# The second attention's softmax sums in four column groups of 32 over 256 columns, its inverse half as wide, its product in eight parts

## The chip, the cores and the metric

One of the eight cores of a Trainium2 chip runs the whole program. The metric is the device time of one execution in microseconds; lower is better. TensorE multiplies matrices, VectorE (DVE) and ScalarE (ACT) work element by element, GpSimd (POOL) does additions and masks, SyncE (SP) starts transfers. Each engine takes its instructions in order and waits for others by semaphores. SBUF and PSUM have 128 rows (partitions); PSUM has eight banks of 512 float32 columns, and matmuls write there.

## What is computed

Three times an attention and a feed-forward part gate each other; the residual stream x is 2048 tokens of 128 features in float32. The second layer, cut to what matters:

```python
K = einsum('bpd,ihd->biph', x, W_K); Q = ...; V = ...      # 16 heads of 64
scores = where(tril, einsum('biph,biqh->biqp', K, Q), -1e10)
attn = softmax(scores / sqrt(64), axis=-1)
z = einsum('biph,biqp->biqh', V, attn)
out = einsum('bqf,df->bqd', z_flat, W_O)
...
x = x + out * silu(moe(xn))
```

In the kernel the softmax is taken without its division: the weighted sums of values are formed from exp(score - maximum), the sums of these exponentials are formed beside them, and the product with the inverse of the sums comes last. The change is in this last step.

## The kernel before

The program is one list of items (`whole_order`); every engine's program walks the same list and emits what it has to do for each item, so the list is the order on every queue. The layers are called 0 to 3 in the code; three of them have a softmax over keys (0, 1, 3). "Second attention" is layer 1.

An attention takes 2 batches of 1024 tokens and 8 pairs of heads each, 16 pairs, and for each pair two chunks `c` of 512 queries. `attention_order` writes the items of one pair from a string of steps (`STEPS[1]`), in which the next pair's preparation is woven into the present one's work:

- `q`, `k`: three matmuls project queries or keys into a PSUM bank; ScalarE copies the rounded half (`qhi`, L1394), VectorE subtracts it for the low half and so empties the bank (`qlo`, L2090); SyncE copies the halves to where the scores want them (L1834, L1838).
- `max`: matmuls whose rows VectorE reduces to the largest score of each query (L2118 for whole blocks, L2129 with a mask, followed by a read of its accumulator). Two masked 128 and 256 column blocks of one head share a bank, which is free after the second.
- `score`, `pv`: scores, exponentials on ScalarE (L1450), and the weighted sums of values (`P<-pr,vt`), both heads of a pair in one bank, head 0 on rows 0 to 63, head 1 on 64 to 127.
- `add`: GpSimd adds the exponentials of a chunk over the blocks of keys into `acc` (128 rows, 2 heads, 512 queries).
- `close` (C in the steps): matmuls of `ones` with `acc` sum over the 128 rows and repeat the sum on every row of the head. Where `at_once` holds, which it does for all of layers 0 and 1 and the last pair of layer 3, two matmuls of 64 columns and 512 moving columns do it, one for each head (each gives two records in the trace). Elsewhere in layer 3 four matmuls of 32 columns and 256 moving columns do: group g on rows 32 g to 32 g + 31 has the sums of head g // 2 and queries 256 (g % 2) and on.
- `yinv`: ScalarE takes the logarithm (L1477) and the exponential of its negative (L1479) into `rd`.
- `div` (D in the steps): VectorE improves the inverse by one Newton step (L2184, L2185; the second one frees the closing's bank) and multiplies the bank of weighted sums by it into `z` (L2191), which frees that bank.
- `out`: after every second pair, 16 matmuls `P<-wo,z` of a chunk.

In `STEPS[1]` chunk 1 of the pair before is closed in the middle of the present pair's work, in the order C1, q0", D1, q1', q1", V1, v0, M1, M0: on VectorE the product D1 is followed by L2090 of the next queries (q1") and then by the maxima M1 and M0. Chunk 0 of the present pair is closed later in the order C0, V1, k1", R0, D0, M4, M7, V4, M8, O0, M9: on VectorE the product D0 is followed directly by maxima, M4 with whole blocks and M7 with four masked ones.

The four PSUM banks 2, 4, 5 and 6 (`aux`) go in turn to projections, closings, maxima, transposes and output matmuls (`Order.add`). A bank is written again when its `free` semaphore says that it has been read. The second matmul of M1 has the bank that q1 had, which L2090 frees; M9's two matmuls (or O0 and M9) have those that the third and fourth maximum of M7 free.

Of the kernel before, what the change touches and what calls it, by code (L numbers as in the profile page):

```python
# [10 lines left out]
ALU = mybir.AluOpType  # L11
AF = mybir.ActivationFunctionType
# [176 lines left out]
def at_once(L, b, p):  # L189

    return L != 3 or (b, p) == (1, 7)


def kts(L, c):
# [704 lines left out]
def tensor_program(nc, m, s, pl):  # L899
# [17 lines left out]
    def run(eng):  # L917
        phase = 0
        for item in od.items:
            kind, k = item[0], item[1:]  # L920
# [5 lines left out]
            if item in od.bank:  # L926
                b, uses, _ = od.bank[item][0]
                ps = m.bank[b]
            L = k[0] if k else None
# [5 lines left out]
            if kind == "xT":  # L935
                L, g = k
# [4 lines left out]
                for j in range(4):  # L941
                    t = P.transpose(ps[:, j * 128:j * 128 + 128], m.xf[:, 4 * g + j, :], m.ident[:])  # L942
                t.then_inc(s.full[b], 1)
            elif kind in ("q", "k"):
                a, bb, pp, c = m.A[L], k[1], k[2], k[3]
# [5 lines left out]
                cols = slice(pp * 128, pp * 128 + wide)  # L951
                if L == 0:
                    wh, wl = a.rq if kind == "q" else a.rk
                    mm3(ps[:], wh[:, cols], wl[:, cols], m.xh[:, tk], m.xl[:, tk], True, True).then_inc(s.full[b], 1)
                    b, uses, _ = od.bank[item][1]
# [3 lines left out]
            elif kind == "v":  # L959
                L, bb, n, o = k  # L960
                a = m.A[L]
# [4 lines left out]
                for i in range(two):  # L966
                    rows = slice(bb * 1024 + (two * n + i) * 128, bb * 1024 + (two * n + i) * 128 + 128)
                    t = mm3(ps[:, i * wv:i * wv + wv], m.xh[:, rows], m.xl[:, rows], a.wv[0][:, o:o + wv], a.wv[1][:, o:o + wv],
                            i == 0, i == two - 1)
                t.then_inc(s.full[b], 1)  # L970
            elif kind == "sn":
                a = m.A[3]
# [3 lines left out]
                for i in range(2):  # L976
                    at, tk = slice(16 - 16 * i, 112 - 16 * i), slice(1024 * k[1] + 512 * i, 1024 * k[1] + 512 * i + 512)
                    t = mm3(ps[0:96, :], a.U[:, at], a.Ul[:, at], m.xh[:, tk], m.xl[:, tk], i == 0, i == 1)
                t.then_inc(s.full[b], 1)
            elif kind in ("snt", "rt_q"):  # L980
                w.wait_ge(*pl.emptied(*(("sn",) + k if kind == "snt" else ("rt_p",) + k)))
                w.wait_ge(s.free[b], uses)
                for j in range(4):
                    t = P.transpose(ps[:, 32 * j:32 * j + 32], m.R[L].lt[j // 2][:, 128 * (j % 2):128 * (j % 2) + 128], m.ident[0:32, 0:32])
                t.then_inc(s.full[b], 1)
            elif kind == "max":
                L, bb, p, c, r, i, part = k
# [11 lines left out]
            elif kind == "rows":  # L999
                L, bb, p, c = k  # L1000
# [3 lines left out]
            elif kind == "score":  # L1004
                L, bb, p, c, kt = k
# [7 lines left out]
                for r in range(2):  # L1013
# [5 lines left out]
                    b, uses, _ = od.bank[item][r if wide > 256 else 0]  # L1019
# [7 lines left out]
                    t = mm(st, l2.bitcast(FR), a.qB[slot][:, qs[0], qs[1]].bitcast(FR), False, True)  # L1027
# [4 lines left out]
            elif kind == "pv":  # L1032
                L, bb, p, c, kt = k
                a, (slot, _) = m.A[L], pl.tile_slot(*k)
                b, uses, _ = od.bank["pv", L, bb, p, c, 0][0]
# [14 lines left out]
            elif kind == "close":  # L1050
# [3 lines left out]
                w.wait_ge(s.acc, pl.adds[k + (4 * c + 3,)])  # L1054
                w.wait_ge(s.free[b], uses)
                acc = a.acc[pl.chunk(*k) % 2]
                if at_once(*k[0:3]):
                    for r in range(2):
                        t = mm(ps[64 * r:64 * r + 64, :], m.ones[:], acc[:, r, :], True, True)
                else:  # L1060
                    for g in range(4):
                        t = mm(ps[32 * g:32 * g + 32, 0:256], m.ones[:, 0:32], acc[:, g // 2, 256 * (g % 2):256 * (g % 2) + 256],
                               True, True)
# [255 lines left out]
def scalar_program(nc, m, s, pl):  # L1319
# [4 lines left out]
    def run(eng):  # L1324
        phase = 0
        for item in od.items:
# [138 lines left out]
            elif kind == "yinv":  # L1465
# [8 lines left out]
                    w.wait_ge(*pl.weighed(*old))  # L1474
                elif old:
                    w.wait_ge(s.fold, 16 * od.nth("fold", *old))
                own.mark(S.activation(a.rd[:], m.bank[b][:], AF.Ln))  # L1477
                own.settle()
                S.activation(a.rd[:], a.rd[:], AF.Exp, scale=-1.0).then_inc(s.inv, 1)  # L1479
            elif kind == "rt_w":  # L1480
                L, = k
                w.wait_ge(s.rt_in, {0: 16 * 5, 1: 16 * 7, 3: 16 * 13}[L])
# [496 lines left out]
def vector_program(nc, m, s, pl):  # L1979
# [4 lines left out]
    def chain(ins):  # L1984

        own.mark(ins)
        own.settle()
# [8 lines left out]
    def run(eng):  # L1996
        phase = 0
        for item in od.items:
# [180 lines left out]
            elif kind == "div" and at_once(*k[0:3]):  # L2179
# [1 line left out]
                a, y, old = m.A[L], m.A[L].rd, pl.put_out(*k)  # L2181
                b, _, _ = od.bank[("close",) + k][0]
                w.wait_ge(s.inv, od.nth("yinv", *k))
                chain(V.scalar_tensor_tensor(out=m.bank[b][:], in0=m.bank[b][:], scalar=-1.0, in1=y[:], op0=ALU.mult, op1=ALU.mult))  # L2184
                V.scalar_tensor_tensor(out=y[:], in0=m.bank[b][:], scalar=2.0, in1=y[:], op0=ALU.add, op1=ALU.mult).then_inc(s.free[b], 1)  # L2185
                w.wait_ge(*pl.emptied("close", *k))
                b, _, _ = od.bank["pv", L, bb, p, c, 0][0]
                w.wait_ge(s.pv, od.nth("pv", L, bb, p, c, kts(L, c)[-1]))
                if old:
                    w.wait_ge(*pl.filled("out", *old))  # L2190
                V.tensor_tensor(a.z[pl.chunk(*k) % 4][:], m.bank[b][:], y[:], ALU.mult).then_inc(s.free[b], 1)  # L2191
            elif kind == "out":
                L, bb, p, c = k
                n0 = bb * 8 + c * 4
# [466 lines left out]
```

## Time and profile before

| | |
|---|---|
| median of 3 runs | 1986.06 us (1983.82 to 1986.65) |
| profiled execution | 1981.67 us, its span 1979.9 us |
| TensorE busy | 1832.5 us (93%), 10080 matmul records |
| VectorE busy | 1336.2 us (67%), 3765 instructions |
| GpSimd busy | 1239.3 us (63%) |
| ScalarE busy | 958.2 us (48%), 2008 instructions |
| chain that ended last | TensorE 61%, VectorE 13%, GpSimd 10%, issue 6%, ScalarE 3%, SyncE's queue 3%, transfers 3% |

Busy shares are means over stages. The second attention runs from about 650 to 1151 us of the span; the same page says TensorE's granted clock was full in nearly all of it. A matmul's end is modelled in the trace, so that neighbours overlap; what a matmul costs is read from its start to the next one's start. "Idle before, released by" in brackets names what ended an engine's wait.

### The profile page before, as it was taken

How to read it: one execution, taken by the hardware profiler on the slowest of the kernel's cores; microseconds unless marked ns; L12 is line 12 of the kernel's file. 1: busy time of each engine (PE TensorE's matmuls, PEld its weight loads, DVE VectorE, ACT ScalarE, POOL GpSimd, SP SyncE). 2: the span in 40 equal slices, each digit the busy share in tenths (PEclk: the TensorE clock that was granted, in tenths of full speed). 3: DMA queues.
4: the chain of work that ended last, by engine and by line, in shares of the span. 5: the costliest groups of instructions: out<-in, count | busy, mean ns of one | idle time of the engine just before them, and what ended most of it. 6: DMA issues, size and time to landing. Idle time of an engine off the chain costs nothing.

```text
span 1979.9 us, 31923 instructions
## 1 busy us (share of the span) xinstructions
PE 1832.5 (93%) x10080; PEld 1273.4 (64%) x10080; DVE 1336.2 (67%) x3765; ACT 958.2 (48%) x2008; POOL 1239.3 (63%) x1454
## 2 busy tenths in 40 slices
PE   5999999999896899999999999999889999988985
PEld 4566666666595566676766567787556666655564
DVE  8899888888344866666667446556677787764633
ACT  2544445455455455554555534546344545544543
POOL 1766788888654467767777710011367888789953
PEclk8999999999998899999999999999789999999997
DMA  5224243232153343543444220000313233323243
GB/s 151 68 66 114 65 104 92 71 70 62 48 180 92 89 102 76 117 93 86 102 95 98 66 89 22 1 13 1 85 41 72 61 72 78 71 67 85 62 126 97
DMA packets 138569, 155.96 MB, mean 79 GB/s; under 512 B 34480, under 2 KB 78800, under 8 KB 138144
## 3 DMA queue, kind: packets, MB, share of 16 engines
q1 hardware_dynamic: 134304, 145.80, 30.0%
q0 software_dynamic: 4096, 8.12, 1.3%
q8 instruction: 81, 1.33, 0.3%
q14 instruction: 88, 0.72, 0.1%
HBM read 47.96 MB, written 17.52 MB: 33 GB/s over the span
## 4 chain that ended last, share of the span: by engine, by line
PE 61%; DVE 13%; POOL 10%; issue 6%; ACT 3%; SPq 3%; DMA 3%; POOLq 0%; DVEq 0%; ACTq 0%
PE P L904 60%; POOL acc L1707 3%; POOL yd L1730 3%; DVE mx L2118 3%; SPq L1834 2%; DMA qA<-hq 2%; DVE P L2129 2%; POOL xg L1721 1%; POOL acc L1704 1%; POOL pr L1685 1%; ACT pr L1450 1%; PE P L1003 1%; POOL z L1713 1%; PE P L942 0%; DVE mx L2129 0%
## 5 line engine op out<-in xcount | busy, mean ns | idle before, releaser
L1707 POOL TENSOR_TENSOR acc<-acc,pr 128x512 f32<-128x512 f32 (+5 forms) x640 | 659.8, 1050 | 43.1 <-ACT pr L1450 18.2
L1450 ACT ACTIVATE pr<-P 128x512 f32<-128x512 f32 (+1 forms) x768 | 396.8, 568 | 327.9 <-PE P L904 285.1
L904 PE MATMUL P<-pr,vt 128*64 128x512 f32 (+3 forms) x2304 | 403.4, 491 | 5.0 <-POOL pr L1685 4.8
L904 PE MATMUL P<-qA,kA 128*128 128x512 f32 (+2 forms) x1024 | 389.1, 383 | 13.9 <-ACT pr L1450 13.1
L904 PE MATMUL P<-qB,kB 128*128 128x512 f32 (+2 forms) x1024 | 368.0, 365 | 0.0
L904 PE MATMUL P<-kA,qA 128*128 128x512 f32 (+2 forms) x1152 | 316.8, 377 | 32.8 <-DMA qA<-hq 11.5
L1685 POOL TENSOR_SCALAR_AFFINE_SELECT pr<-pr 128x256 f32<-128x256 f32 x384 | 156.7, 409 | 277.1 <-ACT pr L1450 218.4
L904 PEld LDWEIGHTS P<-pr,vt 128*64 128x64 f32 x2304 | 154.4, 137 | 226.3 <-issue 189.7
L2118 DVE TENSOR_REDUCE mx<-P 128x1 f32<-128x512 f32 x384 | 243.7, 684 | 35.9 <-PE P L904 33.8
L904 PEld LDWEIGHTS P<-kA,qA 128*128 128x128 f32 x1152 | 193.9, 196 | 98.6 <-issue 24.3
L904 PEld LDWEIGHTS P<-qA,kA 128*128 128x128 f32 x1024 | 195.1, 191 | 90.9 <-ACT pr L1450 45.6
L1704 POOL TENSOR_TENSOR acc<-pr,pr 128x512 f32<-128x512 f32 (+3 forms) x160 | 213.0, 1340 | 58.9 <-ACT pr L1450 58.7
L2129 DVE CUSTOM_DVE_ANT_0 P<-P,maskQ 128x128 f32<-128x128 f32 (+3 forms) x384 | 177.8, 522 | 58.3 <-PE P L904 56.7
L904 PEld LDWEIGHTS P<-qB,kB 128*128 128x128 f32 x1024 | 195.3, 191 | 21.7
L2129 DVE CUSTOM_DVE_ANT_0 P<-P,maskQ,mx 128x384 f32<-128x384 f32 (+3 forms) x384 | 191.2, 555 | 19.0 <-PE P L904 18.2
L1445 ACT ACTIVATE pr<-P 128x512 f32<-128x512 f32 x192 | 86.9, 488 | 87.7 <-PE P L904 80.2
L2184 DVE SCALAR_TENSOR_TENSOR P<-P,rd 128x512 f32<-128x512 f32 x66 | 46.1, 698 | 123.1 <-ACT rd L1479 122.9
L904 PE MATMUL P<-xh,weights 128*128 128x512 f32 (+1 forms) x336 | 110.3, 410 | 6.1 <-DVE mx L2129 2.7
L1730 POOL DMA_INDIRECT yd<-y,ni x64 | 64.0, 1000 | 80.1 <-DVE y L2415 65.0
L2129 DVE DVE_READ_ACCUMULATOR2_ANT mx<- 128x1 f32 x768 | 109.0, 142 | 0.0
L904 PE MATMUL P<-acc,ones 128*64 128x512 f32 (+1 forms) x504 | 92.3, 521 | 9.2 <-POOL acc L1707 6.5
L1740 POOL TENSOR_TENSOR sacc<-xf,bias 128x512 f32<-128x512 f32 x4 | 5.1, 1287 | 152.7 <-DVE bias L2531 152.7
(355 smaller groups left out, 2842.0 us busy)
## 6 DMA issues: line engine op xcount, KB each, us to landing
qA<-hq SPq DMA_DIRECT2D x384, 128.0 KB, 2.4
kA<-stage SPq DMA_DIRECT2D x158, 128.0 KB
qB<-qB SPq DMA_DIRECT2D x96, 128.0 KB, 2.4
kB<-stage SPq DMA_DIRECT2D x79, 128.0 KB
rb<-sum_share SPq DMA_DIRECT2D x60, 128.0 KB, 2.9
yd<-in_c_zero SPq DMA_DIRECT2D x32, 128.0 KB, 2.7
w<-in_L_W SPq DMA_DIRECT2D x16, 256.0 KB, 5.0
xg<-xg SPq DMA_DIRECT2D x24, 129.0 KB
```

The costliest lines, as they stand in the source:

```text
L904: return P.matmul(out, lhs, rhs, start=start, stop=stop)
L1003: P.transpose(ps[0:72, 0:128], m.A[L].mx[pl.chunk(*k) % 2][:], m.ident[:]).then_inc(s.full[b], 1)
L1445: S.activation(a.pr[slot][:, :, 512 - wide:512], src, AF.Exp, scale=0.125).then_inc(s.free[b], 1)
L1450: S.activation(a.pr[slot][:, r, 512 - wide:512], m.bank[b][:, 512 - wide:512], AF.Exp, scale=0.125).then_inc(s.free[b], 1)
L1685: G.affine_select(tile, tile, [[0, 2], [1, 128]], ALU.is_ge, 0.0, 0, -1).then_inc(s.sel, 1)
L1704: G.tensor_tensor(acc[:, :, sl], p0[:, :, sl], pt[:, :, sl], ALU.add).then_inc(s.acc, 1)
L1707: G.tensor_tensor(acc[:, :, sl], acc[:, :, sl], pt[:, :, sl], ALU.add).then_inc(s.acc, 1)
L1730: G.indirect_dma_start(yd[L], bass.IndirectOffsetOnAxis(ap=e.ni[u % 4][0:wide, t:t + 1], axis=0), e.y[u % 4][0:wide, t, :], None).then_inc ...
L1834: Y.dma_start(a.qA[slot][rows, r, :], hq[64 * r:64 * r + 64, :]).then_inc(s.q_dup[slot], 16)
L2118: V.reduce_max(mx[:, 8 + j:9 + j], ps[:, 0:wide], X).then_inc(s.free[b], 1)
L2129: top = V.tensor_tensor_reduce(tile, tile, m.maskQ[:, 512 - wide:512], 1.0, least, ALU.add, ALU.max, mx[:, j:j + 1])
L2184: chain(V.scalar_tensor_tensor(out=m.bank[b][:], in0=m.bank[b][:], scalar=-1.0, in1=y[:], op0=ALU.mult, op1=ALU.mult))
```

## The change

In layer 1 the sums are closed as in most of layer 3, by four matmuls of 32 columns and 256 moving columns, so that the 1024 sums of a chunk lie on 128 rows and 256 columns of the bank. ScalarE's logarithm and exponential and VectorE's Newton step work on these 256 columns. Since the inverses now lie in another place than the weighted sums that they belong to, the product is eight instructions of 32 rows and 256 columns; each takes the inverses of group g for one half of the head's 64 rows. Only the last one frees the bank. Layer 0 and the last pair of layer 3 stay as they were, and so do the waits.

```diff
+def quarters(L, b, p):
+
+    return L == 1 or not at_once(L, b, p)
@@ tensor_program, close
-                if at_once(*k[0:3]):
+                if not quarters(*k[0:3]):
                     for r in range(2):
                         t = mm(ps[64 * r:64 * r + 64, :], m.ones[:], acc[:, r, :], True, True)
                 else:
@@ scalar_program, yinv
-                own.mark(S.activation(a.rd[:], m.bank[b][:], AF.Ln))
+                cols = slice(0, 256 if quarters(L, bb, p) else 512)
+                own.mark(S.activation(a.rd[:, cols], m.bank[b][:, cols], AF.Ln))
                 own.settle()
-                S.activation(a.rd[:], a.rd[:], AF.Exp, scale=-1.0).then_inc(s.inv, 1)
+                S.activation(a.rd[:, cols], a.rd[:, cols], AF.Exp, scale=-1.0).then_inc(s.inv, 1)
@@ vector_program, div
-                chain(V.scalar_tensor_tensor(out=m.bank[b][:], in0=m.bank[b][:], scalar=-1.0, in1=y[:], op0=ALU.mult, op1=ALU.mult))
-                V.scalar_tensor_tensor(out=y[:], in0=m.bank[b][:], scalar=2.0, in1=y[:], op0=ALU.add, op1=ALU.mult).then_inc(s.free[b], 1)
+                y, sums = (t[:, 0:256 if quarters(L, bb, p) else 512] for t in (y, m.bank[b]))
+                chain(V.scalar_tensor_tensor(out=sums, in0=sums, scalar=-1.0, in1=y, op0=ALU.mult, op1=ALU.mult))
+                V.scalar_tensor_tensor(out=y, in0=sums, scalar=2.0, in1=y, op0=ALU.add, op1=ALU.mult).then_inc(s.free[b], 1)
...
-                V.tensor_tensor(a.z[pl.chunk(*k) % 4][:], m.bank[b][:], y[:], ALU.mult).then_inc(s.free[b], 1)
+                z = a.z[pl.chunk(*k) % 4]
+                if quarters(L, bb, p):
+                    for g in range(4):
+                        for half in range(2):
+                            to = slice(64 * (g // 2) + 32 * half, 64 * (g // 2) + 32 * half + 32), slice(256 * (g % 2), 256 * (g % 2) + 256)
+                            t = V.tensor_tensor(z[to], m.bank[b][to], y[32 * g:32 * g + 32, :], ALU.mult)
+                    t.then_inc(s.free[b], 1)
+                else:
+                    V.tensor_tensor(z[:], m.bank[b][:], y, ALU.mult).then_inc(s.free[b], 1)
```

## Rows read from the trace of the kernel before

**Rows 1.** Busy us by stretch: PE, PEld, DVE, ACT, POOL; clock, DMA, GB/s.

```profile
850.00:900.00 50.00, 49.87 (x280) 34.87 (x280) 32.64 (x82) 29.40 (x59) 38.63 (x51) 1.00 0.47 108
```

**Rows 2.** Closing matmuls of 730 to 1112 us: ns least/median/most, first and last start.

```profile
L904 PE MATMUL P<-acc,ones x104: 592/604/644, 733.1 to 1110.7; 128*64 128x512 f32 x104
```

**Rows 3.** Timeline of TensorE around one C1: start us, us, engine, line, operation.

```profile
853.45 1.08 PE L904 MATMUL P<-acc,ones 128*64 128x512 f32 x4
...
859.44 0.46 PE L904 MATMUL P<-kA,qA 128*128 128x384 f32 x2
```

**Rows 4.** Timelines of ScalarE, VectorE and SyncE around the same C1.

```profile
854.57 0.60 ACT L1477 ACTIVATE rd<-P 128x512 f32<-128x512 f32 x1 [1.22 <-PE P L904]
...
855.86 0.70 DVE L2184 SCALAR_TENSOR_TENSOR P<-P,rd 128x512 f32<-128x512 f32 x1 [1.96 <-ACT rd L1479]
...
857.32 0.69 DVE L2191 TENSOR_TENSOR z<-P,rd 128x512 f32<-128x512 f32 x1
857.93 0.68 DVE L2090 TENSOR_TENSOR qB<-P,hq 128x512 fp32r<-128x512 f32 x1
...
861.96 0.60 SPq L1838 DMA_DIRECT2D qB<-qB  x1
```

**Rows 5.** Timeline of one closing of the third attention, 32 columns.

```profile
1507.17 0.64 PE L904 MATMUL P<-acc,ones 128*32 128x256 f32 x8
...
1507.74 0.30 PE L1003 MATMUL P<-ident,mx 128*72 128x128 f32 x1
...
1507.88 0.37 ACT L1456 COPY rd<-P 128x256 f32<-128x256 f32 x1 [0.24 <-PE P L904]
```

**Rows 6.** Timelines of TensorE, ScalarE and VectorE around one C0.

```profile
868.68 1.08 PE L904 MATMUL P<-acc,ones 128*64 128x512 f32 x4
...
869.59 4.68 PE L904 MATMUL P<-pr,vt 128*64 128x128 f32 x24
...
870.78 0.60 ACT L1477 ACTIVATE rd<-P 128x512 f32<-128x512 f32 x1
...
874.77 1.29 DVE L2118 TENSOR_REDUCE mx<-P 128x1 f32<-128x512 f32 x2 [0.54 <-PE P L904]
...
876.93 0.14 DVE L2129 DVE_READ_ACCUMULATOR2_ANT mx<- 128x1 f32 x1
...
877.33 0.14 DVE L2129 DVE_READ_ACCUMULATOR2_ANT mx<- 128x1 f32 x1
...
878.00 0.63 PE L904 MATMUL P<-kA,qA 128*128 128x512 f32 x2
```

**Rows 7.** Timeline of VectorE where an instruction starts at row 64.

```profile
1240.56 0.42 DVE L2544 TENSOR_TENSOR ab<-P,sm 64x256 f32<-64x256 f32 x1
1241.01 0.43 DVE L2543 TENSOR_REDUCE sm<-P 64x4 f32<-64x256 f32 x1
...
1299.55 0.42 DVE L2553 TENSOR_TENSOR ab<-ab,sm 64x256 f32<-64x256 f32 x1
1299.89 0.73 DVE L2480 SCALAR_TENSOR_TENSOR stage<-P,sc,stage 128x512 f32<-128x512 f32 x1
```

**Rows 8.** Timeline of TensorE, starts of two C1 and the C0 behind each.

```profile
943.78 0.65 PE L904 MATMUL P<-acc,ones 128*64 128x512 f32 x2
...
958.23 0.65 PE L904 MATMUL P<-acc,ones 128*64 128x512 f32 x2
...
1065.25 0.65 PE L904 MATMUL P<-acc,ones 128*64 128x512 f32 x2
...
1078.71 0.65 PE L904 MATMUL P<-acc,ones 128*64 128x512 f32 x2
```

**Rows 9.** Chain of waits of 640 to 1200 us: start us, us, what.

```profile
720.11 0.69 DVE z L2191
...
1149.90 0.70 DVE z L2191
1150.65 1.17 PE P L904 x8
```

## The prediction, made before the changed kernel ran

> **What bounds the kernel now.** I read four views. First the busy times by stretch: in the second attention TensorE is busy 49.87 of 50 us at full clock and VectorE 32.64 [rows 1]. So a change here is worth what it does to TensorE's queue, and VectorE's 17 idle us look like room for more work. They are room only if nobody waits for what stands behind the added work. So the second view is the timeline around one closing, engine by engine, to see what VectorE does right behind its product and which TensorE instruction needs that. The third is the same for instructions of the new shapes, which stand in other layers. The fourth is the closings' distances, for waits that could swallow a delay. I call the closing of columns 512 to 1023 of a pair C1, that of columns 0 to 511 C0; each layer-1 pair has one of each, 32 in all, and 26 of them (104 matmul records of 4) lie between 733 and 1111 us, where TensorE bounds [rows 2].
>
> **The closing matmuls.** Four records of 64 columns take 0.91 us until the next matmul starts (868.68 to 869.59) [rows 6]. The third attention already closes in the new way: eight records of 32 columns, 0.57 us to the next start (1507.17 to 1507.74) [rows 5]. So TensorE gains about 0.34 us a closing, at most 0.48 if the switch of column groups behind it cost nothing and the time halved, at least 0.2 if the next matmuls pay once more for it. The sums are there earlier, too: ScalarE began 1.12 us after the closing [rows 3, 4], in the new shape 0.71 us [rows 5]: 0.41 us.
>
> **The inverse.** ScalarE's logarithm of 512 columns took 0.60 us [rows 4], its copy of 256 columns 0.37 [rows 5]; I take 0.43 us off the two activations together. From the start of the first to VectorE's start it was 1.29 us, so 0.86 remain. The scalar_tensor_tensor take 0.70 us each [rows 4]; a VectorE instruction of 256 columns takes 0.42 [rows 7], so 0.27 off each.
>
> **The product.** One instruction of 0.69 us, with 0.61 us from its start to the next one's [rows 4], becomes eight of 256 columns over 32 rows. What matters is the step from one to the next. The trace has both kinds. 64x256 on rows 0 to 63 followed by a 128-row one that also starts at row 0: 1299.55 to 1299.89, 0.34 us, so the next begins before the first has ended. The same shape followed by one that starts at row 64, with no result of the first to wait for: 1240.56 to 1241.01, 0.45 us, so the second begins 0.03 us after the first's end [rows 7]. In the new product every part starts at other rows than the one before it (0, 32, 0, 32, 64, 96, 64, 96). I take 0.455 us a part, 3.64 us for eight, since the row with a change of start rows is the nearest; the bounds are 0.34 and 0.467 (the dependent step, half of 855.86 to 857.32 or 0.73 us [rows 4], less 0.27).
>
> The Trainium skill states this as a rule that speaks against the change ("VectorE: DVE Perf Modes", section "Two Vector instructions with no wait between them"): an instruction whose input or output starts in another group of 32 partitions than the last one's is held until all earlier ones have finished. It makes all eight parts held ones; the rows above agree for the 64-row pieces (0.45 us with a change, 0.34 without), and no row has pieces of 32. The same page's cycle table (120 cycles and the columns, at 0.96 GHz) would make a part 0.39 us and eight 3.1; by it my sum would be some 13 us lower, and the trace's 0.42 us contradicts it.
>
> So VectorE works 3.64 - 0.61 - 0.54 = 2.5 us longer per closing, 80 us in all, of which its idle time would take everything but for three places.
>
> **Place 1, behind C1.** After the product VectorE's queue holds L2090, which subtracts the low half of the next queries, and only then the maxima. L2090 also empties a PSUM bank, and the second maximum matmul behind the closing (859.44) takes exactly that bank. Before, L2090 ran from 857.93 and ended 0.83 us ahead of that matmul [rows 3, 4]. The times from the closing's start: before, first scalar_tensor_tensor at 2.41 us, product at 3.87, L2090 at 4.48, matmul at 5.99. After: ScalarE at 0.71, first scalar_tensor_tensor at 0.71 + 0.86 = 1.57; product at 1.57 + 2 x 0.46 = 2.49; L2090 at 2.49 + 3.64 = 6.13, ended at 6.81; matmul at 6.87 (hand-over 0.06, as from 1150.60 to 1150.65 in [rows 9]). TensorE, in order, stands still: 6.87 - 5.99 = +0.88 us per C1, with the closing's gain already in it. Of 13 C1 in the bound stretch, six are followed by a stretch from C1 to C0 that should be alike; the shortest is 13.46 us (1065.25 to 1078.71), the longest 14.45 (943.78 to 958.23) [rows 8]; the excess over 13.46, 2.2 us in the six, is waiting of TensorE that hides a delay, so I take off 2.1. 13 x 0.88 - 2.1 = +9.3 us. SyncE waits for L2090 too, for the copy at L1838; that was issued at 861.96 [rows 4], behind the query copies, and L2090 now ends at 853.45 + 6.81 = 860.3, so nothing on its queue waits longer.
>
> **Place 2, behind C0.** Here the maxima follow the product directly, the first at 6.09 us after the closing (874.77). ScalarE began 2.10 us after it, since it had exponentials of scores first, which follow TensorE; so only 0.34 us are gained there. After: 2.10 - 0.34 + 0.86 = 2.62, product at 3.54, maximum at 7.18: 1.09 us later. Four maxima further, the third and the fourth (the reads of accumulators at 876.93 and 877.33, ending 0.14 later) free the banks that the matmuls at 878.00 and 0.23 later take, 0.93 and 0.76 us of room [rows 6]. With 0.06 us for the hand-over that leaves 0.87 and 0.70, so TensorE comes 1.09 - 0.87 = 0.22 us later, or 0.39 where the fourth bank is needed at once (seven of the 13; in the other six a block of output matmuls stands between them): 7 x 0.39 + 6 x 0.22 = +4.1 us.
>
> **Place 3, the ends of the layer.** At 720 us the chain of waits runs along VectorE through the product [rows 9]: +2.5 us in full. Two earlier closings cost as above, +0.4 (estimate, some waiting for keys hides part) and +0.9. The last product stands on the chain into the feed-forward part: - 0.41 - 0.43 - 0.54 + (3.61 - 0.69) = +1.5 us, and one late closing gives 0.3 back: together +5.0.
>
> Sum: 9.3 + 4.1 + 5.0 = +18.4 us. The profiled execution took 1981.67 us (span 1979.9 and 1.8 around it), 0.2% under the median of 1986.06; 18.4 us is 0.93%. On the median: 2004.5 us.
>
> **Rivals.** (a) The parts overlap, 0.34 us a step instead of 0.455. For: the 0.34 us pair, and no part needs another's result. Against: that pair starts at the same rows. Then the product ends 0.92 us earlier: C1 costs 13 x (6.87 - 0.92 - 5.99) = - 0.5 us, C0 keeps its 13 x 0.34 = - 4.4, the ends cost 1.5: - 3.4 us, 1982.7, ahead of before, though hardly to be told from no change. Break-even is a step of about 0.37 us.
> (b) The sums don't come earlier, because the switch from 32 to 64 columns ahead of the weighted sums costs what the shorter matmuls give. No row has that switch. Then about 0.4 us more on each of 26 closings: + 11, 2015 us.
> (c) The delays are held, but the stalls are swallowed elsewhere, since TensorE's queue also waits for query copies: the 13.46 us stretch may hold waiting as well. If half of place 1 goes, 2000 us; this lies inside the range.
> That the column groups run one after another, so that the closing is no shorter at all, is ruled out: the eight records together take 0.64 us [rows 5].
>
> **How the numbers follow.** Forecast with (c) 0.78, of it most within 1996 to 2010; (a) 0.14; (b) 0.08. The unknown costs move the sum by + 2.6 (a step of 0.467) and by about 3 either way (the closing's gain); with part of (b) and of the way towards (a) the range is 1992 to 2013. About 0.2%, 4 us, is what a measurement of this kernel can tell from no change. Faster by more than that: 0.07 (part of (a)). Within it: 0.10 (the rest of (a) and the mildest case of (c)). Slower: 0.83.
>
> **What would show it.** Right: parts with 0.45 us between starts, ending before the next starts; TensorE idle of about 1.2 us ahead of the second maximum behind each C1, released by L2090 (before there was none); C1 to C0 longer by 0.9 us, C0 to C1 by 0.2 to 0.4; eight closing records with about 0.57 us to the next start. Wrong: a step near 0.34; a step far over 0.46 with pieces of 32 rows; maxima behind C1 that wait for something else; or a loss that sits outside the second attention.

## The result

| | before | after |
|---|---|---|
| median of 4 runs | 1984.94 us (1983.57 to 1986.65) | 2004.43 us (2002.61 to 2006.59) |
| ratio to before, 95% interval | | 1.0111 (1.0092 to 1.0131) |
| profiled execution, its span | 1981.67, 1979.9 us | 2002.93, 2001.2 us |
| TensorE busy | 1832.5 us | 1833.0 us |
| VectorE busy | 1336.2 us | 1408.4 us |

The kernel is slower: by 19.5 us from median to median (a ratio of 1.0098), by 21.3 us between the two profiles, by some 22 us by the ratio on record, whose interval holds all three; 18.4 us was forecast. The page of the profile after, engines:

```profile
PE 1833.0 (92%) x10208; PEld 1267.7 (63%) x10208; DVE 1408.4 (70%) x3989; ACT 944.7 (47%) x2008; POOL 1239.8 (62%) x1454
```

VectorE has 72 us more (80 told), TensorE 0.5: what TensorE gains and loses doesn't show in its busy time. It shows in a stretch of the second attention (busy us of TensorE, its weight loads, VectorE, ScalarE, GpSimd, then clock, DMA share, GB/s), which answers to [rows 1]:

```profile
862.00:912.00 50.00, 47.90 (x287) 33.36 (x285) 38.99 (x103) 27.04 (x57) 36.89 (x50) 1.00 0.44 101
```

At the same full clock TensorE now stands still for 2.1 us in 50. For whom, the groups of instructions by line tell (busy us, mean ns, then idle us ahead of them and who ended it), 742 to 1110 us; first before, then after:

```profile
L904 PE MATMUL P<-kA,qA 128*128 128x512 f32 (+2 forms) x296 | 73.6, 360 | 1.2 <-DMA qA<-hq 0.8 <-issue 0.2
```
```profile
L909 PE MATMUL P<-kA,qA 128*128 128x512 f32 (+2 forms) x286 | 75.5, 366 | 12.1 <-DVE qB L2096 8.2 <-DVE mx L2135 2.2 <-issue 1.7
L909 PE MATMUL P<-wo,z 128*128 128x128 f32 x191 | 23.9, 278 | 2.2 <-DVE mx L2135 2.2
```

L2096 is L2090 of before, L2135 the masked maxima (L2129 of before): the two places of the prediction, by name.

**Behind C1.** TensorE, ScalarE and VectorE after, around the C1 at 928.24 us; it answers to [rows 3, 4]:

```profile
928.24 0.64 PE L909 MATMUL P<-acc,ones 128*32 128x256 f32 x8
928.81 2.37 PE L909 MATMUL P<-pr,vt 128*64 128x128 f32 x16
...
934.96 0.91 PE L909 MATMUL P<-kA,qA 128*128 128x384 f32 x5 [0.84 <-DVE qB L2096]
```
```profile
928.94 0.38 ACT L1483 ACTIVATE rd<-P 128x256 f32<-128x256 f32 x1 [0.80 <-PE P L909]
929.35 0.42 ACT L1485 ACTIVATE rd<-rd 128x256 f32<-128x256 f32 x1
```
```profile
929.80 0.43 DVE L2191 SCALAR_TENSOR_TENSOR P<-P,rd 128x256 f32<-128x256 f32 x1 [1.11 <-ACT rd L1485]
930.27 0.42 DVE L2192 SCALAR_TENSOR_TENSOR rd<-P,rd 128x256 f32<-128x256 f32 x1
930.73 3.46 DVE L2203 TENSOR_TENSOR z<-P,rd 32x256 f32<-32x256 f32 x8
934.22 0.69 DVE L2096 TENSOR_TENSOR qB<-P,hq 128x512 fp32r<-128x512 f32 x1
```

The closing costs 0.57 us to the next start (0.91 before, [rows 6]), but the second maximum starts 0.05 us after L2096's end and 6.72 us after the closing, where it was 5.99.

**Behind C0**, around the C0 at 881.83 us, TensorE and then VectorE; it answers to [rows 6]:

```profile
881.83 0.64 PE L909 MATMUL P<-acc,ones 128*32 128x256 f32 x8
882.39 4.73 PE L909 MATMUL P<-pr,vt 128*64 128x128 f32 x24
...
891.39 0.90 PE L909 MATMUL P<-kA,qA 128*128 128x512 f32 x2 [0.35 <-DVE mx L2135]
```
```profile
885.44 3.45 DVE L2203 TENSOR_TENSOR z<-P,rd 32x256 f32<-32x256 f32 x8
888.92 1.29 DVE L2124 TENSOR_REDUCE mx<-P 128x1 f32<-128x512 f32 x2
...
891.20 0.14 DVE L2135 DVE_READ_ACCUMULATOR2_ANT mx<- 128x1 f32 x1
```

The matmul at 891.39 follows the read that ends at 891.34.

From here on each kernel is told by four numbers of its trace, beside its ratio to the kernel before: the stretch from the layer's first closing to its fourth ("early"), and the sums of the 13 distances from C1 to C0 and of the 13 from C0 to C1 behind that.

| kernel | ratio (interval) | early | C1 to C0 | C0 to C1 |
|---|---|---|---|---|
| before | | 55.25 | 189.56 | 201.06 |
| after | 1.0111 (1.0092 to 1.0131) | 62.28 | 198.00 | 206.89 |
| only the closing, short product | 0.9969 (0.9957 to 0.9981) | 54.59 | 190.43 | 197.43 |
| only the product in eight | 1.0341 (1.0318 to 1.0363) | 66.46 | 220.41 | 223.02 |
| only C0 | 1.0062 (1.0042 to 1.0082) | 62.10 | 193.05 | 206.77 |
| only C1 | 1.0070 (1.0044 to 1.0097) | 57.30 | 198.31 | 201.07 |
| parts in pairs by output rows | 1.0103 (1.0075 to 1.0131) | 62.35 | 198.16 | 206.84 |
| parts grouped by rows | 1.0045 (1.0028 to 1.0062) | 61.40 | 193.84 | 201.57 |
| L2096 first | 1.0099 (1.0073 to 1.0125) | 62.41 | 195.78 | 206.79 |
| product divided | 1.0068 (1.0055 to 1.0080) | 62.01 | 192.90 | 203.28 |
| output matmuls later, nothing else | 1.0050 (1.0033 to 1.0066) | 58.29 | 192.01 | 200.97 |
| divided again | 1.0052 (1.0035 to 1.0069) | 61.96 | 174.40 | 216.07 |
| divided, middle pairs only | 1.0002 (0.9991 to 1.0014) | 58.28 | 173.97 | 216.09 |
| change without the first two pairs | 1.0098 (1.0080 to 1.0117) | 57.00 | 198.89 | 206.79 |

(In the two kernels before the last one an output block has moved from the one distance to the other; there only the sum of both compares.)

### The profile page after: what moved, and what is told of

Its sections match the earlier page's. It is cut to its first block, busy times and chain, and to the rows that moved or that the text cites. A ratio compares the mean times of both kernels' runs of the same rounds, so it can differ in the third digit from the quotient of the medians.

```text
span 2001.2 us, 32403 instructions
## 1 busy us (share of the span) xinstructions
PE 1833.0 (92%) x10208; PEld 1267.7 (63%) x10208; DVE 1408.4 (70%) x3989; ACT 944.7 (47%) x2008; POOL 1239.8 (62%) x1454
## 4 chain that ended last, share of the span: by engine, by line
PE 55%; DVE 21%; POOL 8%; issue 7%; ACT 3%; DMA 3%; SPq 2%; POOLq 0%; DVEq 0%; ACTq 0%
PE P L909 54%; DVE z L2203 4%; DVE mx L2124 3%; POOL yd L1736 3%; POOL acc L1713 2%; DVE P L2135 2%; DMA qA<-hq 1%; POOL acc L1710 1%; SPq L1840 1%; POOL xg L1727 1%; POOL pr L1691 1%; ACT pr L1455 1%; DVE qB L2096 1%; DVE mx L2135 1%; DMA xl<-yd 1%
## 5 line engine op out<-in xcount | busy, mean ns | idle before, releaser
L909 PE MATMUL P<-kA,qA 128*128 128x512 f32 (+2 forms) x1152 | 323.7, 379 | 47.7 <-DVE qB L2096 12.0
L909 PEld LDWEIGHTS P<-pr,vt 128*64 128x64 f32 x2304 | 149.6, 137 | 226.2 <-issue 190.8
L2135 DVE CUSTOM_DVE_ANT_0 P<-P,maskQ 128x128 f32<-128x128 f32 (+3 forms) x384 | 178.2, 521 | 48.2 <-PE P L909 47.5
L2135 DVE CUSTOM_DVE_ANT_0 P<-P,maskQ,mx 128x384 f32<-128x384 f32 (+3 forms) x384 | 190.1, 556 | 13.4 <-PE P L909 12.4
L2203 DVE TENSOR_TENSOR z<-P,rd 32x256 f32<-32x256 f32 x256 | 107.5, 420 | 4.1
L2135 DVE DVE_READ_ACCUMULATOR2_ANT mx<- 128x1 f32 x768 | 109.9, 143 | 0.0
L2191 DVE SCALAR_TENSOR_TENSOR P<-P,rd 128x512 f32<-128x512 f32 (+1 forms) x66 | 37.6, 569 | 98.1 <-ACT rd L1485 97.8
L909 PE MATMUL P<-wo,z 128*128 128x128 f32 x768 | 97.2, 280 | 5.4 <-DVE z L2203 2.7
```

Of the source, the lines that this page charges most:

```text
L909: return P.matmul(out, lhs, rhs, start=start, stop=stop)
L2135: top = V.tensor_tensor_reduce(tile, tile, m.maskQ[:, 512 - wide:512], 1.0, least, ALU.add, ALU.max, mx[:, j:j + 1])
L2191: chain(V.scalar_tensor_tensor(out=sums, in0=sums, scalar=-1.0, in1=y, op0=ALU.mult, op1=ALU.mult))
L2203: t = V.tensor_tensor(z[to], m.bank[b][to], y[32 * g:32 * g + 32, :], ALU.mult)
```

## Experiments: gain and cost apart

**The closing alone.** Closing and inverse as in the changed kernel; the product, in two instructions of 128 rows, leaves out that each inverse has to meet its own queries.

```diff
-                    for g in range(4):
-                        for half in range(2):
-                            ...
+                    for half in range(2):
+                        to = slice(0, 128), slice(256 * half, 256 * half + 256)
+                        t = V.tensor_tensor(z[to], m.bank[b][to], y, ALU.mult)
```

> The closing and the inverse as in the changed kernel, but the product in two instructions of 128 rows and 256 columns (it takes the inverses of other queries, so the result is wrong). What the closing gives by itself: each of the 26 closings in the bound stretch gives 0.23 to 0.29 us of TensorE, 6.8 us, of which the waits for query copies may take 1 to 2, and the shorter chains at the layer's ends give about 1: 6 to 7 us under the kernel before, a ratio of 0.9965. Rival, the gain of the closing is lost elsewhere on TensorE or in waits for copies: ratio 1.000.

Measured: ratio 0.9969. The distances from C0 to C1 are 14.44 and 16.24 us instead of 14.73 and 16.52: 0.28 us per closing come through. From C1 to C0 nothing does (190.43 against 189.56): there TensorE waits for query copies, 2.8 us in 742 to 1110 us against 0.8 before:

```profile
L909 PE MATMUL P<-kA,qA 128*128 128x512 f32 (+2 forms) x292 | 73.4, 362 | 3.6 <-DMA qA<-hq 2.8 <-issue 0.6
```

So the rival that the switch of columns eats the gain (b) falls: the gain is real, and some 6 us is all that the change gives in this order of the work.

**The product alone.** Closing and inverse as before, the product in eight parts whose inverses have their rows:

```diff
-                V.tensor_tensor(a.z[pl.chunk(*k) % 4][:], m.bank[b][:], y[:], ALU.mult).then_inc(s.free[b], 1)
+                            t = V.tensor_tensor(z[to], m.bank[b][to], y[to], ALU.mult)
```

> The kernel before with the product alone in eight parts of 32 rows and 256 columns; closing and inverse are 512 wide as before. Place 1 with the numbers of the changed kernel: L2096 starts 3.87 + 3.49 = 7.36 us after the closing and the second maximum at 7.98 instead of 5.99, + 2.1 us per C1 with what follows a stop; place 2: the first maximum at 8.39 instead of 6.09, + 1.5 to 1.7 per C0; 13 of each less 2 us of swallowed waits are + 45 us, the ends some + 10: 55 us over the kernel before, ratio 1.028. Rival, most of the change's loss comes from the column groups of the closing, and VectorE's idle time covers the product: ratio under 1.005.

Measured: 1.0341, some 67 us; 2.37 us a C1 and 1.69 us a C0. The product is the loss. What TensorE waits for in 740 to 1110 us are the same releases, and no copy:

```profile
L909 PE MATMUL P<-kA,qA 128*128 128x512 f32 (+2 forms) x254 | 70.7, 373 | 27.8 <-DVE qB L2096 21.3 <-DVE mx L2135 3.4 <-DVE mx L2124 3.1
```

It is larger than forecast in two places, and in both TensorE's granted clock was 0.50 (1.2 GHz) for a time, as place 3 below shows for the changed kernel. The early stretch (66.46 us) has 10.2 us at this clock. At C1 2.1 us was told, less what copies swallow; three of the 13 distances from C1 to C0, and they alone, have 3.4 us at it and are each 1.6 us longer than their like. Without these 4.8 us a C1 costs 2.0 us, as told. TensorE stands still behind every C1 in this kernel; why the clock fell behind three of them isn't shown.

**C0 alone and C1 alone.**

```diff
-    return L == 1 or not at_once(L, b, p)
+    return L == 1 and c == 0 or not at_once(L, b, p)
```

With C1 alone it says `c == 1`.

> The changed kernel, but only the closings C0 (columns 0 to 511 of each pair) are in the new way. If the places are what they seem: C0 to C1 longer by 0.53 and 0.35 us as in the changed kernel, 5.8 us in 13, C1 to C0 as before, and the early chains (some + 6 us at about 680 and 720 us): + 11 us, ratio 1.0055. Rival, the losses come from VectorE's total load, so that either half of the change takes about half: ratio 1.005 too, but then C1 to C0 is longer as well.

> The changed kernel, but only the closings C1 (columns 512 to 1023) are in the new way. The places as told: C1 to C0 longer by 0.8 to 0.9 us, less what waits for copies swallow, 8.4 us in 13; C0 to C1 as before, early stretch + 1: + 9 us, ratio 1.0047. Rival, a delay behind C1 is caught up by the next C0 when that one is short: under + 3 us, ratio 1.001.

Measured: 1.0062 and 1.0070. With C0 alone C0 to C1 is longer by 5.7 us, with C1 alone by nothing, and C1 to C0 by 8.8 us: each place keeps its price without the other. What stopped TensorE, first with C0 alone, then with C1 alone:

```profile
L909 PE MATMUL P<-kA,qA 128*128 128x512 f32 (+2 forms) x288 | 74.0, 364 | 6.2 <-DMA qA<-hq 3.1 <-DVE mx L2135 2.2 <-issue 0.8
```
```profile
L909 PE MATMUL P<-kA,qA 128*128 128x512 f32 (+2 forms) x287 | 73.6, 361 | 9.8 <-DVE qB L2096 8.7 <-issue 0.7 <-DMA qA<-hq 0.4
```

One thing was not as told: with C0 alone C1 to C0 is 3.5 us longer as well. The line gives 3.1 us of waits for query copies (0.8 before); L2096 isn't in it, so this is not the stop behind C1. Why more copies come late in this kernel wasn't followed up.

## Experiments: what a part costs

**Pairs by output rows.**

```diff
-                    for g in range(4):
-                        for half in range(2):
+                    for g, half in ((0, 0), (1, 0), (0, 1), (1, 1), (2, 0), (3, 0), (2, 1), (3, 1)):
```

> The changed kernel with its eight parts in another order: the two parts that write the same 32 rows of z stand together, so that output and PSUM input start at the same row in four of the eight steps and only the inverses' rows change. If only the rows of the output or of the PSUM input decide, those four steps shrink from 0.43 to 0.34 us, the product is 0.38 us shorter, and 26 closings give some 9 us: 1995. If a change of the start row of any operand holds the next instruction: the same steps of 0.42 to 0.46 us, 2004.

Measured: 1.0103, not to be told from after. The group of eight takes 3.46 us as it did, every step 0.42 to 0.46:

```profile
927.56 3.46 DVE L2203 TENSOR_TENSOR z<-P,rd 32x256 f32<-32x256 f32 x8
```

In this order four steps change only the rows of the inverses; in the changed kernel four steps change only those of output and PSUM input (these two always together). Both cost the same, 0.42 to 0.44 us.

**Grouped by rows.** Three parts write into unused columns, and inverses don't meet their own queries: the kernel keeps the eight parts and leaves out the right product.

```diff
+                    right = slice(256, 512)
+                    parts = [(z, slice(0, 128), slice(0, 256)), (z, slice(0, 32), right)]
+                    for first in (0, 32, 64):
+                        parts += [(a.rd, slice(first, first + 32), right), (z, slice(first + 32, first + 64), right)]
+                    for to, rows, cols in parts:
+                        t = V.tensor_tensor(to[rows, cols], m.bank[b][rows, cols], y[rows, :], ALU.mult)
```

> The changed kernel with other eight parts of 256 columns (the product is wrong: inverses of other queries, and three parts go into unused columns): all operands of a part start at the same row, in the order 0, 0, 0, 32, 32, 64, 64, 96, the first of 128 rows. Start rows decide: the four steps without a change take 0.34 us, those with one 0.43 to 0.46, the product 3.1 instead of 3.49 us, 2004 less some 9: 1995. Rival, a part of 256 columns has its fixed cost whatever its rows: all steps 0.43, 2004.

Measured: 1.0045. VectorE's eight parts, by their starts:

```profile
926.09 0.74 DVE L2205 TENSOR_TENSOR z<-P,rd 128x256 f32<-128x256 f32 x2
926.76 0.40 DVE L2205 TENSOR_TENSOR rd<-P,rd 32x256 f32<-32x256 f32 x1
927.18 0.42 DVE L2205 TENSOR_TENSOR z<-P,rd 32x256 f32<-32x256 f32 x1
927.52 0.41 DVE L2205 TENSOR_TENSOR rd<-P,rd 32x256 f32<-32x256 f32 x1
927.94 0.42 DVE L2205 TENSOR_TENSOR z<-P,rd 32x256 f32<-32x256 f32 x1
928.29 0.41 DVE L2205 TENSOR_TENSOR rd<-P,rd 32x256 f32<-32x256 f32 x1
928.72 0.43 DVE L2205 TENSOR_TENSOR z<-P,rd 32x256 f32<-32x256 f32 x1
929.18 0.69 DVE L2096 TENSOR_TENSOR qB<-P,hq 128x512 fp32r<-128x512 f32 x1
```

Where the rows stay, a step is 0.33 to 0.35 us (two in the 0.67 us from 926.09 to 926.76, 927.18 to 927.52, 927.94 to 928.29); where they change, 0.42 (926.76 to 927.18, 927.52 to 927.94), 0.43 and, out of the product, 0.46. The parts are equally long, 0.40 to 0.43 us; only the start of the next one differs. The product is 0.40 us shorter, and so is the distance from C0 to C1: 14.85 against 15.26 and 16.46 against 16.86 us. From C1 to C0, where copies are waited for as well, 0.32 us of it come through on average; 9.5 us in the 26, of 10.4.

The Trainium skill's rule ("VectorE: DVE Perf Modes", section "Two Vector instructions with no wait between them") says that a change of the starting group of 32 rows of any input or of the output is enough to hold an instruction; these two runs agree, with 0.43 us held and 0.34 us not, though no step changes the output alone.

## Experiments: places in VectorE's queue

**L2096 first.**

```diff
-    ... C1 q0" D1 q1' + q1" V1 ...
+    ... C1 q0" q1' + q1" D1 V1 ...
```

> The changed kernel with one item moved: L2096, which empties the bank of the next queries, stands ahead of the closing's inverse and product D1 on VectorE instead of behind them. Place 1 as told: TensorE's stop ahead of the second maximum behind each C1 (0.97 us in the changed kernel) goes; the next narrow place is the third matmul that takes a bank from M0 (0.64 us of room in the iterations with an output block), so about 0.3 us remain there in six of 13; with 2 us swallowed by the waits for query copies that gives 8 us less than the changed kernel, 1996 (1993 to 1999). Rival, VectorE's added work costs the same wherever it stands, since the maxima behind it are late anyway: no change, 2004.

Measured: 1.0099, hardly less than after. VectorE around the C1 at 929.37 us, and TensorE behind it:

```profile
931.48 0.69 DVE L2096 TENSOR_TENSOR qB<-P,hq 128x512 fp32r<-128x512 f32 x1 [1.65 <-ACT hq L1399]
...
933.00 3.46 DVE L2203 TENSOR_TENSOR z<-P,rd 32x256 f32<-32x256 f32 x8
936.49 0.57 DVE L2135 CUSTOM_DVE_ANT_0 P<-P,maskQ 128x384 f32<-128x384 f32 x1
```
```profile
934.92 1.00 PE L909 MATMUL P<-kA,qA 128*128 128x384 f32 x6
...
937.21 2.05 PE L909 MATMUL P<-wo,z 128*128 128x128 f32 x16 [0.37 <-DVE mx L2135]
```

The six maximum matmuls at 934.92 no longer stop, so the wait was named rightly. But L2096 has to wait for ScalarE's half of the queries until 2.11 us after the closing, the product starts 3.63 us after it instead of 2.49, and the maxima 7.12 instead of 6.59 us. The stops have moved to whoever needs the maxima's banks. The rival held, with a remainder: where an output block stands in the pair, C1 to C0 became 15.6 instead of 16.1 us; in the others it stayed at 14.3. Some 2 us in all, not 8.

**The product divided.** The step after: don't change the order, divide the product among the idle times of VectorE. `SPLIT` says how many parts stand at D, at E and at G.

```diff
+SPLIT = {0: (5, 5, 8), 1: (5, 6, 8)}
-    ... q0 q0' S ... D1 q1' + q1" V1 S v0 S M1 M0 S O1 v1 M2 + S M5 M3 ... D0 + M4 S M7 + S + V4 M8 O0 M9 ...
+    ... q0 O0' q0' S ... D1 q1' + q1" E1 V1 S v0 S M1 M0 G1 S v1 M2 + S O1 M5 M3 ... D0 + M4 S M7 G0 + S + V4 M8 M9 ...
```

> The changed kernel with the eight parts divided among VectorE's idle times: behind C1 five stand ahead of L2096, one between it and the maxima, two behind M0; behind C0 five ahead of M4 and three behind M7; the output matmuls O1 and O0 come later, since their z is ready later (0.9 and 0.7 us). If what costs is the place of the parts in VectorE's queue, and not their time as such: L2096 ends 5.4 us after C1, with 0.3 us of room, M4 waits for TensorE again, and both stops go; what is left is the gain of the closing as in the kernel with a short product, less 0.1 to 0.3 us where maxima behind the last parts are late: ratio 0.998 to the kernel before (0.9965 to 1.000). Rival, VectorE between two closings has no time left (its maxima are late wherever the parts stand, as when L2096 was moved): ratio 1.005 to 1.010.

> The kernel before with O1 and O0 later, at the places that they have in the kernel with the divided product: no part of the change. If this move does nothing by itself, ratio 1.000 (0.999 to 1.001), and a gain of the divided product is the closing's. Rival, the move alone gives or takes something by other banks for the maxima and other waits for copies: a ratio beyond 0.998 or 1.002.

Measured: 1.0068, and 1.0050 for the later output matmuls alone. Both stops of the change are gone, and two new ones have come. One is the control's: VectorE adds the output block ahead of the maxima, and idles for it,

```profile
867.37 0.69 DVE L2199 TENSOR_TENSOR sacc<-P,sacc 128x512 f32<-128x512 f32 x1 [1.53 <-PE P L904]
```

which makes C1 to C0 15.63 instead of 15.23 us in these pairs, without anything of the change. The control's ratio is some 10 us; its profile shows 6.9, of which 2.4 are these waits and 3.0 lie in the early stretch. The other is the divided kernel's: the three last parts make M8 late, and the next queries' matmul needs its bank:

```profile
L914 PE MATMUL P<-xh,weights 128*128 128x512 f32 x96 | 31.3, 408 | 2.2 <-DVE mx L2148 2.2
```

**Divided again.** The last parts and the output matmuls were moved once more:

```diff
-    ... q0 O0' q0' S ... M1 M0 G1 S v1 M2 + S O1 M5 M3 ... D0 + M4 S M7 G0 + S + V4 M8 M9 ...
+    ... q0 q0' S O0' ... M1 M0 S v1 M2 + S M5 M3 G1 ... D0 O1 + M4 S M7 + S + V4 M8 G0 M9 ...
```

> The divided product again, with three items moved. The last three parts behind C0 stand behind M8 instead of M7, since in the run before the next queries' matmul waited for a bank of M8 behind every C0 (0.45 us); the last two behind C1 stand behind M3, ahead of M6; the output matmuls O1 stand behind D0 and O0 two items later, since O1 ahead of M5 and M3 alone cost 0.40 us in every second pair. If these two stops are all that the divided product still costs, C0 to C1 comes to 14.44 and 16.24 us and C1 to C0 of the pairs with an output block to 15.0 less the block, as with the short product: ratio 0.997 to the kernel before (0.996 to 0.9985). Rival, each move makes the next item on VectorE late, and there is no place for 2.9 us more: ratio 1.002 to 1.006.

Measured: 1.0052. Between the fourth closing and the 26th behind it the kernel is no slower than before (390.47 us; before 390.62, after 404.89). But with the short product this stretch took 387.86 us, and two things still stop TensorE in 742 to 1110 us:

```profile
L914 PE MATMUL P<-kA,qA 128*128 128x512 f32 (+2 forms) x296 | 71.2, 356 | 2.4 <-DMA qA<-hq 2.4
L1013 PE MATMUL P<-ident,mx 128*72 128x128 f32 x24 | 7.1, 295 | 3.7 <-DVE mx L2148 3.7
```

The second is VectorE's work again: in the pairs with an output block the transposes of the maxima, 15.1 us behind C0, wait 0.61 us for the last maxima, ahead of which VectorE has the output block and the three last parts. Which of the two makes them late wasn't tried. So VectorE takes 2.5 us more per closing here at the price of the closing's gain, not for nothing. The rest of the loss lies at the ends of the layer.

**Divided, without the ends.**

```diff
-    return L == 1 or not at_once(L, b, p)
+    return L == 1 and 2 <= 8 * b + p < 15 or not at_once(L, b, p)
```

The last pair's O0 is issued in its old place as well.

> The divided product of the run before, but the first two pairs and the last one of the layer close in the old way, and the last output block of chunk 0 is issued where it was. In the run before TensorE between 740 and 1115 us was as fast as before the change (0.8 us less over 24 distances), and its loss of some 10 us lay ahead of it (7 us) and behind it (4 us). If those two places are the early pairs' products and the late output block: both go, ratio 1.000 to the kernel before (0.9985 to 1.0015). Rival, the moved output matmuls cost at the layer's ends by themselves: ratio 1.003.

Measured: 1.0002 (0.9991 to 1.0014): all of the loss is gone, and none of the closing's gain has come. The 26 distances sum up to 390.06 us, 2.2 more than with the short product, with the same stop of the transposes (3.7 us in 742 to 1110 us). The early stretch took 3.7 us more than there (58.28 and 54.59 us), with TensorE's clock at 0.50 for 3.4 us of it and at full in the other. These two are 5.9 of the 7.0 us between the two profiled spans. The later output matmuls alone, in these places, weren't run. No order that was tried with the right product beats the kernel before.

**The change without the first two pairs.**

```diff
-    return L == 1 or not at_once(L, b, p)
+    return L == 1 and 8 * b + p >= 2 or not at_once(L, b, p)
```

> The changed kernel as it is, but the first two pairs of the layer close in the old way. If the eight parts cost what the profiles show ahead of 740 us (54.6 to 58.3 us from the layer's first closing to its fourth where pair 0 closes in the old way, 61.4 to 62.3 in the new way): 4 to 7 us less than the changed kernel, and 1 more from the first pair of closings behind it: ratio 1.008 to the kernel before (1.0065 to 1.0095). Rival, the early stretch differs by chance (waits for key copies): ratio 1.011.

Measured: 1.0098 (1.0080 to 1.0117), which excludes neither. Its trace has the early stretch at 57.0 us instead of 62.3, and the first C1 to C0 at 15.28 instead of 16.10, as the first theory says, though part of the 5.3 us is TensorE's clock (place 3 below); but what lies behind the 26 distances took 866.8 us in it and 855.9 in the changed kernel, in code that is the same (855.9 to 861.8 in all the others). The comparison of whole runs doesn't settle the price of the early stretch.

## Why the prediction was right, step by step

**The parts.** 0.42 to 0.46 us a step and 3.49 us for the product, with 0.455 and 3.64 taken: the row with a change of start rows was the right one, and rival (a) falls with it. It was right for its reason, too: grouped by rows the same parts step by 0.34 us where the rows stay. One detail was not as told: the first part starts at the rows of the instruction ahead of it; the eight held steps are the seven between the parts and the one to the instruction behind the last (0.46 us). The break-even, a step of about 0.37 us, wasn't reached by any run: grouped by rows, at 3.09 us for the eight (0.386 a step), the ratio was still 1.0045, with 4.8 us lost in the 26 distances and 6.1 in the early stretch.

**Place 1.** From the closing's start: ScalarE 0.70 (0.71 forecast), first scalar_tensor_tensor 1.56 (1.57), product 2.49 (2.49), L2096 5.98 (6.13), second maximum 6.72 (6.87). The whole difference is the step's. The idle time named as a sign, about 1.2 us, shows as 0.83 to 0.87 us behind nine of the 13. Behind the stop another 0.10 us is lost, so that a C1 cost 0.81 to 0.88 us in five of the seven distances with an output block (0.55 and 0.58 in two), against 0.88. In the six distances that were said to hide 2.1 us, 3.1 us came through of 6 x 0.85: 2.0 hidden. 8.4 us in all, 9.3 forecast.

**Place 2.** 0.52 to 0.54 us in seven and 0.34 to 0.37 in six, with 0.39 and 0.22 forecast: 5.8 us instead of 4.1. The first maximum came 7.09 us after the closing (7.18), but from there to the end of the third bank's read it took 2.42 us, and 2.30 before; why isn't shown. The matmul that needs the third bank was 0.24 us late (9.56 us after the closing; 9.32 before), the one that needs the fourth 0.42 (0.22 and 0.39 told). What the sum lacks is again the 0.10 us behind a stop: pairing the matmuls of both traces one by one, the step from the stopped matmul to the next is 0.10 us longer in each place.

**Place 3** was mis-sized. The last product came out as told: the output matmuls behind it start 6.01 us after the last closing, 4.59 before, 1.41 us later with 1.5 forecast. The late closing gave nothing back (+0.1 instead of -0.3). All that lies behind the 26 distances is still 0.2 us shorter than before, since the code behind the layer, which is the same, was faster in this trace; between the other traces it differs by more than that. The early stretch cost 7.0 us against 3.8.

The term that failed is the first early closing, "+0.4 (estimate, some waiting for keys hides part)". Its distance to the next closing went from 20.90 to 25.22 us: +4.3. The chain of waits before and after, same columns as in [rows 9]:

```profile
684.49 2.35 DMA kA<-stage
...
686.88 0.74 PE P L904 x4
```
```profile
684.28 0.28 ACT rd L1483
...
685.96 0.41 DVE z L2203
...
689.45 0.70 DVE mx L2124
```

TensorE before, and TensorE after:

```profile
687.52 0.63 PE L942 MATMUL P<-ident,xf 128*128 128x128 f32 x4
```
```profile
687.71 1.22 PE L909 MATMUL P<-kA,qA 128*128 128x256 f32 x4 [2.16 <-DMA kA<-stage]
690.29 1.08 PE L947 MATMUL P<-ident,xf 128*128 128x128 f32 x4 [1.35 <-DVE mx L2124]
```

The key copies release TensorE in both. But ScalarE reaches this closing's logarithm only some 6 us after the closing, behind its copies into `xf` and `stage`; from there the product of 3.5 us outlasts the copies, and the transposes of `xf` need a bank that the maximum behind the product reads. They start 9.62 us after the closing before (677.90) and 12.20 us after it now (678.09): a second stop, and 2.58 us of the 4.3. (0.65 us of this is no part of the change: ScalarE starts on `xf` 3.32 us after the closing, 2.67 before, and nothing changed stands ahead of that.) The prediction took the waiting for keys as a cover that shortens the delay and didn't work out how late VectorE's chain ends there.

The other 1.74 us are lost behind this stop, where nothing is waited for. There the same matmuls take twice the step, 0.21 instead of 0.11 us from transpose to transpose, until 694 us. This is TensorE's clock (columns as in [rows 1]), from this closing to the next before and after, then after alone:

```profile
677.90:698.80 20.90, 18.73 (x102) 11.25 (x101) 15.28 (x37) 10.78 (x26) 12.63 (x21) 1.00 0.31 72
```
```profile
678.09:703.31 25.22, 20.80 (x106) 12.80 (x105) 18.31 (x45) 10.41 (x26) 13.25 (x22) 0.86 0.26 60
687.21:694.04 6.83, 4.97 (x20) 3.88 (x22) 5.78 (x18) 1.56 (x3) 2.58 (x5) 0.50 0.17 40
```

The granted clock was 0.50 (1.2 GHz) for 6.8 us, after waits of TensorE of 0.9 and 2.2 us and across the third of 1.4, and full before. How much of this belongs to the change stays open. Where this closing has the eight parts in one run, in six kernels, the distance is 25.1 to 26.0 us, always with the clock at 0.50 for 6.8 us. Where it is in the old way or has the short product, the distance is 20.7 and 20.9 us in the two traces at full clock (the kernel before is one), and 22.7 us in the four that have 3.4 us at 0.50. So the change costs 2.4 to 5.2 us here, and no trace has the eight parts there at full clock. The prediction had no term for the clock. The other two early closings cost 0.84 us (0.9) and 1.87 us (2.5).

**Rivals.** (a) and (b) fell as told; (c) was said to lie inside the range, and the waits for copies hide what they were said to hide. The mechanism of places 1 and 2 was right and their sum nearly so; that the total came so near is in part luck. In the two profiles the three places cost 8.4, 5.8 and 8.5 us, 22.8 in all, against 9.3, 4.1 and 5.0: 0.9 too much stands against 1.7 and 3.5 too little. The code behind the layer took 1.7 us off by itself, and the medians lie 19.5 us apart, the profiles 21.3.

## What to carry to other kernels

An engine that is idle a third of the time has no room for an instruction in a place where another engine waits for what stands behind it: cost an added instruction by the first bank, buffer or semaphore that the queue behind it releases, and by that release's room. Moving the waiting release ahead only hands the stop to the next one. Dividing the added work among the idle times took the loss away only after several moves, each found by the next stop's releaser, and with the old closing in three of the 16 pairs; it came out even, with one stop left. Look at the granted clock of a stretch before its length is put down to waits: here the same matmuls took twice the step for 6.8 us. Count instructions of VectorE by the step to the next start, and look whether rows change: here eight parts cost 3.5 us where the same columns on unchanged rows would have cost 2.7 (an estimate: eight steps of 0.34).

## What the runs showed of the hardware

Four things that the prediction didn't have. A change of start rows of the inverses alone (in SBUF) holds the next VectorE instruction as long as a change of output and PSUM input: 0.43 us against 0.34. After a stop TensorE's step to the next matmul was 0.10 us longer, in both places. And the switch from 32 columns back to 64 costs little: of the 0.31 to 0.34 us that a closing gives, the weighted sums behind it give back 0.05 to 0.08, by the matmuls of both traces paired one by one. Last, the clock: between the layer's first closing and its fourth the traces differ in how long TensorE's granted clock is 0.50, and the early stretch follows it: about 55 us with none, 57.0 to 58.3 us with 3.4 us, 61.4 to 62.4 us with 6.8 us, and 66.5 us with 10.2 us. The longer waits and the lower clock come together in these kernels, so the figures don't say what either costs alone.
